# Row maxima of causal attention in 32-query blocks on four column quadrants of TensorE, their shift through DRAM, and a five-stage pipeline

**Profile.** The page is one execution under the profiler, slowest core; times in us unless marked ns, Lnnn a source line. Parts: engine busy times, 40 slices in busy tenths (PEclk is TensorE's granted clock), DMA queues, the critical chain, the costliest instruction groups (busy, mean ns, idle before and its releaser), DMA issues.

```text
span 828.9 us, 20452 instructions
## 1 busy us (share of the span) xinstructions
PE 724.8 (87%) x6316; PEld 476.9 (58%) x6316; DVE 603.0 (73%) x1556; ACT 477.8 (58%) x933; POOL 354.1 (43%) x584
## 2 busy tenths in 40 slices
PE   3899999999999999999999999998889869979900
PEld 2466656566666666666666656664557546657700
DVE  3887878888888878888788888886497995332141
ACT  2476667776676776777766777666536414543300
POOL 3144334443344443444433444335214367754534
PEclk9999999999999999999999999999989989999955
DMA  3303311111111111111111111110102105334420
GB/s 99 111 14 112 99 37 33 32 38 53 36 32 32 32 54 41 32 32 32 51 44 32 32 32 44 51 26 13 39 28 88 39 26 146 118 94 137 122 72 30
DMA packets 67666, 45.87 MB, mean 55 GB/s; under 512 B 8264, under 2 KB 60026, under 8 KB 67632
## 3 DMA queue, kind: packets, MB, share of 16 engines
q1 hardware_dynamic: 65584, 41.65, 18.1%
q0 software_dynamic: 2048, 3.80, 1.4%
HBM read 22.87 MB, written 14.31 MB: 45 GB/s over the span
## 4 chain that ended last, share of the span: by engine, by line
PE 48%; DVE 29%; issue 13%; POOL 5%; DMA 2%; ACT 1%; SPq 1%; DVEq 1%; POOLq 0%; ACTq 0%
PE bank L622 8%; DVE part_max L1163 7%; PE bank L637 6%; PE bank L662 5%; PE bank L677 5%; PE bank L640 3%; PE bank L900 2%; PE bank L649 2%; PE bank L886 2%; PE bank L599 2%; PE bank L726 2%; PE bank L600 2%; PE bank L681 2%; DVE row_max L1163 2%; DVE rot L1097 2%
## 5 line engine op out<-in xcount | busy, mean ns | idle before, releaser
L1526 POOL TENSOR_SCALAR_AFFINE_SELECT probs<-probs 128x256 f32<-128x256 f32 (+1 forms) x384 | 188.3, 491 | 331.3 <-ACT probs L934 324.9
L934 ACT ACTIVATE probs<-bank 128x512 f32<-128x512 f32 x384 | 226.0, 599 | 81.9 <-PE bank L662 76.0
L1163 DVE TENSOR_REDUCE part_max<-bank 128x4 f32<-128x512 f32 x256 | 175.8, 687 | 54.7 <-PE bank L637 31.5
L637 PE MATMUL bank<-KM,QS 128*128 128x512 bf16 x384 | 147.5, 384 | 13.1 <-DVE part_max L1163 9.3
L662 PE MATMUL bank<-QS,KM 128*128 128x256 bf16 (+1 forms) x1024 | 141.8, 246 | 2.6 <-ACT probs L934 1.8
L662 PEld LDWEIGHTS bank<-QS,KM 128*128 128x128 bf16 x1024 | 86.1, 98 | 65.8 <-ACT probs L934 4.3
L1163 DVE TENSOR_REDUCE row_max<-bank 128x4 f32<-128x512 f32 x128 | 87.5, 683 | 20.4 <-PE bank L640 20.4
L640 PE MATMUL bank<-mask_neg,ident_bf 128*128 128x512 bf16 x256 | 97.3, 380 | 0.0
L677 PE MATMUL bank<-probs,V 128*32 128x256 f32 x1024 | 81.8, 391 | 0.0
L622 PE MATMUL bank<-parts,sel 128*128 128x256 bf16 x384 | 71.0, 276 | 0.0
L816 PE MATMUL bank<-fw,KM 128*128 128x128 f32 x512 | 63.6, 284 | 4.7 <-DVE resid L1318 3.2
(11 more groups left out here) (185 smaller groups left out, 1178.0 us busy)
## 6 DMA issues: line engine op xcount, KB each, us to landing
KM<-KS SPq DMA_DIRECT2D x128, 64.0 KB, 2.0
x_in<-in_L_attn_x SPq DMA_DIRECT2D x32, 128.0 KB, 2.2
x_res<-in_L_attn_x SPq DMA_DIRECT2D x32, 128.0 KB, 2.3
x_rows<-x SPq DMA_DIRECT2D x32, 128.0 KB, 1.9
x_in<-x_rows SPq DMA_DIRECT2D x16, 256.0 KB, 3.0
out<-y_out SPq DMA_DIRECT2D x16, 256.0 KB, 2.4
w<-in_L_ffn_W SPq DMA_DIRECT2D x16, 256.0 KB, 3.0
slot_inputs<-empty_slots SPq DMA_DIRECT2D x4, 322.5 KB, 2.8
```

The source lines that it names most:

```text
L637: mm = pe.matmul(max_ring[i % 2][:, :], QS[m.par][:, j, qb * P:(qb + 1) * P], KM[m.par][:, :, j, kb * P:(kb + 1) * P], start=True, stop=(q ...
L934: act.activation(probs[:, i, :], score_ps[i % 2][:, :], ACT.Exp, scale=SCALE).then_inc(p_sb, 1)
L1163: dve.tensor_reduce(to, max_ring[i % 2][:, :].rearrange("p (g k) -> p g k", k=P), AX.X, ALU.max).then_inc(max_rd, 1)
L1526: pool.affine_select(out=diag, in_=diag, pattern=[[0, heads], [1, P]], compare_op=ALU.is_ge, fill=0.0, base=0, channel_multiplier=-1).then ...
```

**Timings so far.**

| what | value |
|---|---|
| time, median of 3 | 833.84 us (831.47 to 833.98) |
| the profiled execution: span in the trace | 828.9 us |
| its own time | not listed apart from those three |
| PE busy / weight loads | 724.8 us (87%) / 476.9 us |
| DVE, ACT, POOL busy | 603.0, 477.8, 354.1 us |
| reductions for the maxima, L1163 | 384, 175.8 + 87.5 us |
| score matmuls L637 and mask matmuls L640 | 384 and 256, 147.5 + 97.3 us |
| additions of the shift to QS, L1183 | 64, 41.2 us |
| copies of keys to KM, issue to landing | 128, 64 KB each, 2.0 us |
| chain that ended last | PE 48%, DVE 29%, issue 13% |

**Computes.**

```
x: (32, 256, 128) f32; 16 heads of 8
Q = rope(x @ Wq.T + bq);  K = rope(x @ Wk.T + bk);  V = x @ Wv.T + bv
#   rope: of each pair (even, odd) only cos*even - sin*odd is kept, the odd place is 0
scores = Q @ K.T / sqrt(8);  scores = where(causal, scores, -1e10)
y = softmax(scores) @ V;     y = y @ Wo.T + bo
x = layernorm(x + y)
# then a mixture of experts on the 8192 tokens: 8 experts, top 2, capacity 320,
# a token that overflows an expert gets gelu(x @ fw1) @ fw2; residual and layernorm
x = layernorm(x + moe(x))
```

**Patch.**

- The maxima are taken by blocks of 32 queries. A block's four matmuls, one for each tile of four heads, write to four quadrants of 32 partitions of one bank, each from weights of 128 rows x 32 columns. A block of queries sees only the keys up to its own end (32 to 256), and eight blocks x four heads are packed into 10 banks. The mask is added by matmuls of 32 weight columns on the last 32 keys of each head.
- The shift is transposed by one matmul, copied by ScalarE, written to DRAM, and read back from there into the rows of QS that were empty; the matching rows of KM are set to one once, ahead of the first step. The eight matmuls, the two additions and the ones added with the copy of keys are gone.
- The pipeline has five stages (f, m, p, b, w): units 0 to 5 of the maxima run in m's stage, 6 to 9 in p's, with the values' projection and the shift. QS, KM and xT have four buffers in place of two; some tiles of the later stages move into the space of QS and KM.
- The order within a step changes on TensorE, ScalarE and VectorE.

```diff
+BLK = P // JT
+QBLOCKS = T // BLK
+RING = 4
...
+MAX_BANKS = (((7, 0, 2),), ((7, 2, 2),), ((6, 0, 2),), ((6, 2, 2),), ((5, 0, 2),), ((5, 2, 2), (0, 0, 4)),
+             ((4, 0, 3),), ((4, 3, 1), (1, 0, 4)), ((3, 0, 4),), ((2, 0, 4),))
+UNITS = len(MAX_BANKS)
...
+        early_keys = mask_neg[:, :].rearrange("p (g k) -> p g k", k=P)[:, :, 0:BLK]
...
-        QS = [sb(f"QS{i}", [P, JT, T], BF16) for i in range(2)]
+        q_ring = sb("q_ring", [P, RING, JT, T], BF16)
+        QS = [q_ring[:, i, :, :] for i in range(RING)]
         KS = [sb(f"KS{i}", [P, JT, T], BF16) for i in range(2)]
-        KM = [sb(f"KM{i}", [P, GROUPS, JT, T], BF16) for i in range(2)]
+        KM = [sb(f"KM{i}", [P, GROUPS, JT, T], BF16) for i in range(RING)]
         V1 = [sb(f"V1{i}", [P, QB, JT // 2, V_COLS]) for i in range(2)]
...
-            step(seq(0), None, None, None)
-            step(seq(1), seq(0), None, None)
-            step(seq(2), seq(1), seq(0), None)
-            for n in range(3, 6):
-                step(seq(n), seq(n - 1), seq(n - 2), seq(n - 3))
-            with e.Fori(0, (BATCH - 6) // 2) as t:
-                step(seq(6, t), seq(5, t), seq(4, t), seq(3, t))
-                step(seq(7, t), seq(6, t), seq(5, t), seq(4, t))
-            step(None, seq(BATCH - 1), seq(BATCH - 2), seq(BATCH - 3))
-            step(None, None, seq(BATCH - 1), seq(BATCH - 2))
-            step(None, None, None, seq(BATCH - 1))
+            def at(k):
+                live = [k - d if 0 <= k - d < BATCH else None for d in range(5)]
+                step(*(None if n is None else seq(n) for n in live))
+
+            for k in range(2 * RING):
+                at(k)
+            with e.Fori(0, (BATCH - 2 * RING) // RING) as t:
+                for c in range(2 * RING, 3 * RING):
+                    step(*(seq4(c - d, t) for d in range(5)))
+            for k in range(BATCH, BATCH + 4):
+                at(k)
...
+            sp.wait_ge(km_picks, 2)
+            for i in range(1, RING):
+                sp.dma_start(KM[i][USED_ROWS:SLOT, :, :, :].rearrange("p g j t -> p (g j t)"),
+                             KM[0][USED_ROWS:SLOT, :, :, :].rearrange("p g j t -> p (g j t)")).then_inc(km_rows_in, 16)
+
+            def copy_keys(m):
+
+                sp.wait_ge(k_sb, m.n * 2 + 2)
+                if m.least >= RING:
+                    sp.wait_ge(s_ps, m.n * TILES - 3 * TILES)
+                for g in range(GROUPS):
+                    rows = slice(g * SLOT, g * SLOT + USED_ROWS)
+                    sp.dma_start(KM[m.mod][rows, g, :, :], KS[m.par][rows, :, :]).then_inc(km_dma[m.par], 16)
+
+            def place_shift_rows(p):
+
+                sp.wait_ge(shift_rows_sb, p.n + 1)
+                if p.least >= 2:
+                    sp.wait_ge(shift_dma[p.par], p.half * 16)
+                sp.dma_start(shift_dram[p.par], shift_rows[:, :]).then_inc(shift_out_dma, 16)
+                sp.wait_ge(shift_out_dma, p.n * 16 + 16)
+                sp.dma_start(QS[p.mod][USED_ROWS:SLOT, :, :].rearrange("p j (s q) -> p j s q", q=BLK),
+                             shift_dram[p.par].rearrange("(s r) (j q) -> r j s q", r=SHIFT_ROWS, q=BLK)
+                             ).then_inc(shift_dma[p.par], 16)
+
...
-            def maxima(m, i):
-
-                j, kind = divmod(i, 3)
-                qb, kb = ((0, 0), (1, 0), (1, 1))[kind]
-                if i == 0:
-                    pe.wait_ge(km_dma[m.par], m.half * 64 + 64)
-                    pe.wait_ge(q_sb, m.n * 2 + 2)
-                elif i >= 2:
-                    pe.wait_ge(max_rd, m.n * TILES + (i - 1))
-                elif m.least >= 1:
-                    pe.wait_ge(q_shifted, m.n * 2)
-                mm = pe.matmul(max_ring[i % 2][:, :], QS[m.par][:, j, qb * P:(qb + 1) * P],
-                               KM[m.par][:, :, j, kb * P:(kb + 1) * P], start=True, stop=(qb != kb))
-                if qb == kb:
-                    mm = pe.matmul(max_ring[i % 2][:, :], ident_bf[:, :], mask_neg[:, :], start=False, stop=True)
+            def maxima(x, u):
+
+                if u == 0:
+                    pe.wait_ge(km_dma[x.par], x.half * 64 + 64)
+                    pe.wait_ge(q_sb, x.n * 2 + 2)
+                    if x.least == 0:
+                        pe.wait_ge(km_rows_in, 16 * (RING - 1))
+                if u >= 2 or x.least >= 1:
+                    pe.wait_ge(max_rd, x.n * UNITS + (u - 1))
+                at = 0
+                for s, g0, count in MAX_BANKS[u]:
+                    keys = (s + 1) * BLK
+                    for j in range(JT):
+                        pe.matmul(max_ring[u % 2][j * BLK:(j + 1) * BLK, at:at + count * keys],
+                                  QS[x.mod][:, j, s * BLK:(s + 1) * BLK], KM[x.mod][:, g0:g0 + count, j, 0:keys],
+                                  start=(at == 0), stop=False)
+                    at += count * keys
+                at = 0
+                for s, g0, count in MAX_BANKS[u]:
+                    keys = (s + 1) * BLK
+                    for j in range(JT):
+                        diagonal = max_ring[u % 2][j * BLK:(j + 1) * BLK, at:at + count * keys].rearrange(
+                            "p (g k) -> p g k", k=keys)[:, :, keys - BLK:]
+                        mm = pe.matmul(diagonal, ident_bf[:, 0:BLK], early_keys[:, 0:count, :], start=False,
+                                       stop=((s, g0, count) == MAX_BANKS[u][-1]))
+                    at += count * keys
                 mm.then_inc(max_ps, 1)
 
-            def place_shift(m):
-                pe.wait_ge(shift_sb, m.n + 1)
-                for half in range(2):
-                    for j in range(2):
-                        for qb in range(QB):
-                            at = (half * 2 + j) * GROUPS
-                            mm = pe.matmul(max_ring[half][:, j * T + qb * P:j * T + (qb + 1) * P],
-                                           shift[:, qb, at:at + GROUPS, :], ident_bf[:, :], start=True, stop=True)
-                    mm.then_inc(shift_ps, 1)
+            def place_shift(p, f):
+                pe.wait_ge(shift_sb, p.n + 1)
+                if f is not None:
+                    pe.wait_ge(rope, f.n * 7 + 2)
+                elif p.least >= 1:
+                    pe.wait_ge(shift_rows_sb, p.n)
+                pe.matmul(proj_ps[0:QBLOCKS * SHIFT_ROWS, 0:P], shift[:, :, :, :].rearrange("p s l g -> p (s l g)"),
+                          ident_bf[:, :], start=True, stop=True).then_inc(shift_ps, 1)
 
             def scores(b, i):
                 j, kind = divmod(i, 3)
-                if kind == 0 and j % 2 == 0:
-                    pe.wait_ge(q_shifted, b.n * 2 + (j // 2 + 1))
+                if i == 0:
+                    pe.wait_ge(shift_dma[b.par], b.half * 16 + 16)
...
                 if f is not None:
                     transpose_x(f)
+                maximum(p, 6)
                 if w is not None:
                     transpose_o(w)
                 score(0)
                 if f is not None:
                     project(f)
                 score(1)
-                maximum(0)
-                score(2)
-                maximum(1)
+                maximum(p, 7)
                 if w is not None:
                     transpose_y(w)
+                score(2)
+                maximum(p, 8)
+                if p is not None:
+                    project_v(p, f)
                 score(3)
-                maximum(2)
-                score(4)
+                maximum(p, 9)
                 if w is not None:
                     out_project(w)
+                score(4)
                 if b is None and w is not None:
 
                     pe.wait_ge(moe_in, MOE_CONSTS)
                     hidden(seq(0))
-                maximum(3)
+                value(0)
                 score(5)
-                value(0)
-                maximum(4)
+                if p is not None:
+                    place_shift(p, f)
+                maximum(m, 0)
                 score(6)
-                maximum(5)
+                maximum(m, 1)
                 score(7)
-                maximum(6)
+                value(1)
+                maximum(m, 2)
                 score(8)
-                value(1)
-                maximum(7)
-                score(9, 10)
-                keys(0)
-                maximum(8)
-                score(11)
                 if w is not None:
                     transpose_x1(w)
+                keys(0)
+                score(9)
+                maximum(m, 3)
                 keys(1)
-                maximum(9)
+                score(10)
                 value(2)
                 queries(0)
-                maximum(10)
+                maximum(m, 4)
+                score(11)
+                queries(1)
                 if w is not None:
                     route(w)
-                queries(1)
-                maximum(11)
+                maximum(m, 5)
                 value(3)
...
+            def copy_shift_rows(p):
```

(151 more changed lines are left out.)

108 lines of the change are left out of this document (53 added, 55 removed).

**Effect.** Slower: a run takes 9.2% more time than it did.

The changed kernel takes 910.38 us (median of 4, 904.54 to 918.57) against 832.65 us before; the ratio is 1.092, 95% interval 1.088 to 1.097. The forecast was 790. The ratio leaves out the longest run (918.57 us), which was in a slower state than the other three.

What follows compares the result with a forecast made beforehand. TensorE, busy 194 of 200 us, was taken as the bound: 834 - 62 (2.0 us a step over 31 steps) + 18 (extra step 7, setup 6, stalls 5) = 790 us, 8 times in 10 within 764 to 820.

Steps and rivals of the forecast that it cites:

- one more, partly filled step (7 us): Attention pipeline: the longer pipeline adds one more, partly filled step, counted as 7 us against the gain.
- 5 us for all new waits: Attention pipeline: 5 us in total counted for new stalls, as ScalarE does copies between the last exponentials.
- new stalls at the copies between the last exponentials and at the values: ScalarE now copies between the last exponentials that the values wait for; the reason given for 5 us of stalls.
- 3.3 us for the 96 small matmuls: TensorE, each step: 96 small quadrant matmuls cost 3.3 us, taken between 2.4 (streaming alone) and 4.0 (0.042 each).
- the 0.5 us of waits: TensorE, each step: about 0.5 us of waits go, 0.28 for a reduction and 0.17 for the shift.
- the quadrants run side by side: TensorE: matmuls on four quadrants overlap; if bf16 ones don't, 4.3 us more a step and near 985 us.
- doesn't take over: VectorE loses two additions and a quarter of twelve reductions, about 3 us a step, so it doesn't become the bound.
- the DMAs of the shift are in time: The shift's two DMAs fit in their half step, if each lands in 2.0 us as the key copies do.
- 2.4 us of streaming: TensorE, each step: streaming alone of 5632 columns in each of four column quadrants would take 2.4 us.
- the 20 wide matmuls: TensorE, each step: 12 score and 8 mask matmuls of 512 columns go, at 0.22 us each, 4.4 us.
- the 2.0 us a step that were forecast: TensorE's saving: 4.4 + 0.4 (eight shift matmuls) + 0.5 - 3.3 = 2.0 us a step, 62 us over 31 steps.
- the setup on GpSimd: Two selections over 4096 columns ahead of the first step, some 5 us each, 6 us counted as exposed.

**Why the prediction was wrong.**

The changed kernel takes 1.092 times as long as before (910 us against 833), where 790 us was forecast. The first two points below make it slower, the others took the gain away.

**A cost that was left out: TensorE stalls at the jump back of the longer loop body. This is the main cause.** The prediction has no term for the loop; for the longer pipeline it counts only one more, partly filled step (7 us). With four buffers of queries and keys the loop must hold four steps, and its body on TensorE went from 729 to 2027 instructions. At each of the five jumps back TensorE stood for 4.0 to 4.6 us with no semaphore to wait for (21.2 us in all), and the granted clock fell to 0.84 in the step that followed, so two steps of 17.8 us became some 22 and 21. With the pipeline written out without a loop, and nothing else changed, the kernel took 864.7 us: 45.7 of the 77.7 us. So less than half of that is the idle time itself; the rest is slower work behind it. Two of the five rounds have a further step of 19.8 us, at a clock of 0.91 with no stall ahead; what lowered it there isn't shown. The kernel before with six steps in its loop (2149 instructions) took 1.018 of its time, with a stall of 2.8 to 4.6 us at each of three jumps; with four steps (1439 instructions) it kept its time (1.001), and had no stall. So the size is the cause, not the shift's way through DRAM. (With six steps VectorE waited for nothing that the profile shows as well, 8.6 us in three waits, so TensorE's share in those 16 us isn't separated; in the changed kernel only TensorE did.) The Trainium skill, "Runtime: NRT & Kernel Launch", section "Instruction fetch mechanics", gives TensorE an instruction memory of 2048 instructions, refilled in blocks of 256. By that number 1439 fits and 2149 doesn't, and the runs agree; 2027 would just fit, and the trace says that it doesn't. The same section of the Trainium skill says that a taken branch stalls when its target isn't in the current window of two pages. If a page is such a block, two are 512 instructions; here the jump back over 1439 shows no stall, so for TensorE the measurement decides.

**A stall that was sized too small: 5 us for all new waits.** The new order puts the transposes of x1 right behind the eighth score tile, while their input comes over an exponential, a mask and a reciprocal root on GpSimd, and the layernorm on VectorE behind two reductions. TensorE stood there for 1.2 to 1.7 us in each step. With the transposes moved behind one placement of keys, one score tile and one unit of the maxima, the loop already gone, the kernel took 834.5 us in place of 864.7: 30 us. The prediction looked for new stalls at the copies between the last exponentials and at the values. The wait there is real (0.29 us on GpSimd's mask ahead of the last values), but small.

**The gain that wasn't there: 3.3 us for the 96 small matmuls, and the 0.5 us of waits.** It was right that the quadrants run side by side (the four products of 512 columns start within 0.23 us, about what one of them takes to stream), and that VectorE has less to do and doesn't take over (it works 525 us in place of 603, 2.4 us a step less where some 3 had been counted). It was also right that the DMAs of the shift are in time: TensorE has no wait on them in the steady steps. But TensorE pays about 0.1 us each time it goes from full width to quadrants and again back, and a step has ten units of the maxima, seven of them with full-width work on both sides. By the starts in a kernel with the same columns on full width the price is 0.2 us at these seven and 0.1 at the other three, 1.7 us a step; with 2.4 us of streaming that makes an estimated 4.1 us, where the prediction had 3.3 and the 20 wide matmuls took 4.4. Putting the 48 masks into 12 wide matmuls moved a step by 0.1 us of 16.8, so their number isn't the cost; with products and masks on full width, the same columns and banks, one unit took 0.48 us in place of 0.68. The Trainium skill, "TensorEngine Tiling (Array Packing)", section "Tiling Modes", has the rule that a change of tiling mode drains TensorE; the starts in the trace agree with it, at 0.09 us on the way in. The 0.5 us of waits did not come back either: without the loop and with the later transposes TensorE is idle for 0.5 us a step, as before the change, now for GpSimd's mask and ahead of a placement of keys. Of the 2.0 us a step that were forecast 0.6 came, and only in that repaired kernel.

**The step that turned TensorE's time into the kernel's.** The prediction took every microsecond off TensorE as one off the step, since TensorE was busy 194 of 200 us. With the quadrants' overhead taken out as well, TensorE's busy time fell from 194.0 to 178.6 of 200 us, 1.5 us a step, and the step from 16.8 only to 16.5 us; TensorE then waited 0.9 us a step for the layernorm and 0.75 for GpSimd's masks. In this order of work the chain over VectorE, GpSimd and ScalarE is nearly as long as TensorE's row of work. The step of 15.4 us that the forecast counted on (17.4 less 2.0) wasn't reached even so. Whether another order would bring it down isn't tested; one move of that kind gave 1.0 us a step above.

**What one more stage costs.** The first logits came at 83.1 us in place of 65.0, 18.1 us later, where 13 us had been forecast for the stage and for the setup on GpSimd (its two selections took 3.6 us each, where some 5 had been counted). Without the loop and with the later transposes the first logits come at 81.2 us, and the steady step is 16.8 us where it was 17.4, which over the 31 steps gives back 16.7 us, and the start takes 16.1 of them. That is why even this repaired kernel is no faster than the one before (1.002, interval 1.000 to 1.004). How the 16 us split between the extra stage and the setup is only read from the trace: the first placement of keys starts 4.0 us later (17.63 against 13.61), and the rest, some 12 us, would be the fifth stage's. No run separated them.

**What to carry over.**

Before a ring is lengthened, count the instructions of the loop body on each engine and not only the buffers: here a body of 1439 on TensorE was free, and with one of 2027 the five jumps cost 46 us. A TensorE that is busy 97% of the time can still be nearly level with a chain through the other engines; follow what each late item (here the layernorm's output) comes over before placing it in TensorE's order. And price quadrants by the number of changes between full width and quadrants, 0.2 us for there and back, not only by columns.

**What the runs showed of the hardware.**

- Instructions fetched in straight order cost nothing that is seen: 66 packets on the instruction queue without the loop, no stall; 79 with it, and five stalls of 4.0 to 4.6 us.
- With a stall of 4 us the granted clock fell too: it was 1.00 from the start of the step ahead of the jump to the jump's end, and 0.84 in the step behind, where TensorE was busy 19.33 us for the work of 16.32.
- GpSimd's work held up VectorE at the start. Timeline of the kernel after:

```profile
8.32 7.37 POOL L1579 TENSOR_SCALAR_AFFINE_SELECT KM<-KM 32x4096 bf16<-32x4096 bf16 x2 [0.24 <-POOL KM L1573]
...
10.64 1.58 DVE L1174 TENSOR_TENSOR rot<-rot_even,rot_odd 128x256 f32<-128x256 f32 x1
12.25 3.59 DVE L1180 CAST parts<-rot 128x256 bf16<-128x256 f32 x1
```

The same two instructions took 0.42 and 0.29 us before, and the cast ends at 15.84, just behind the second selection (15.69). The subtraction ends 0.3 us behind the first selection (11.93). So the setup reached the path in a way that no semaphore shows: it seems to have kept VectorE from its work, though no run took the selections away. (SyncE waits for it as well: TensorE's second transposes of x stand 1.47 us for their load.) The Trainium skill, "SBUF — State Buffer", section "SBUF: two separate sides", has it that the two engines share a pair of ports, and that of a GpSimd instruction and a VectorE one in a two-port mode, or with two inputs in SBUF where the GpSimd one reads SBUF, the first to start holds the pair for the whole instruction, while the other blocks. The trace agrees, with 3.3 us lost on the cast and 1.2 on the subtraction.
